# Moving one GpSimd weight split behind the row scatters, and the last batch's routing steps to slots 2, 3 and 5

**Profiler page.** How to read it: one execution, slowest core, us unless ns; L and a number is a source line. 1 busy time by engine, 2 the same in 40 slices (tenths; PEclk the granted TensorE clock), 3 DMA queues, 4 the chain that set the end, 5 groups by cost and what they waited for, 6 DMA issues and landing times.

```text
span 314.8 us, 6196 instructions
## 1 busy us (share of the span) xinstructions
PE 272.5 (87%) x1803; PEld 165.6 (53%) x1803; DVE 199.3 (63%) x666; ACT 188.1 (60%) x309; POOL 137.1 (44%) x179
## 2 busy tenths in 40 slices
PE   3699899999999999999991999989799899999700
PEld 1364444334544245443430422279699899999600
DVE  7859766986688896875472256184595445555336
ACT  2262587998778996789981488734245455555200
POOL 6210922661246344641487207523277744444600
PEclk9979799999999999999998799999799999999955
DMA  4300063011101101000111101123022332200173
GB/s 117 102 1 0 2 159 92 1 46 47 45 11 36 26 23 57 2 22 26 40 45 43 45 1 54 36 66 82 27 77 90 106 92 80 68 35 27 42 264 144
DMA packets 19927, 17.93 MB, mean 57 GB/s; under 512 B 4232, under 2 KB 16584, under 8 KB 19896
## 3 DMA queue, kind: packets, MB, share of 16 engines
q1 hardware_dynamic: 15656, 11.75, 13.5%
q0 software_dynamic: 2272, 4.72, 4.2%
q10 hardware_dynamic: 1968, 1.07, 1.1%
HBM read 10.75 MB, written 6.78 MB: 56 GB/s over the span
## 4 chain that ended last, share of the span: by engine, by line
PE 58%; DVE 13%; issue 10%; POOL 7%; ACT 5%; DMA 3%; SPq 2%; POOLq 0%; DVEq 0%; ACTq 0%
PE AV L1366 13%; PE S L1353 8%; PE R L1504 6%; ACT tanh L721 4%; POOL xrows L558 4%; PE R L1315 4%; PE R L1301 3%; PE AV L1491 2%; PE S L1472 2%; PE AV L1432 2%; PE R L1336 2%; PE R L1491 2%; PE S L1477 2%; PE S L1476 2%; PE S L1473 2%
## 5 line engine op out<-in xcount | busy, mean ns | idle before, releaser
L721 ACT ACTIVATE tanh<-S 128x1024 f32<-128x1024 f32 x128 | 123.5, 1027 | 32.9 <-PE S L1353 32.2
L1366 PE MATMUL AV<-tanh,gvz 128*32 128x512 f32 x512 | 69.2, 612 | 0.0
L632 POOL DMA_INDIRECT yrows<-proj,qkT x39 | 37.3, 958 | 38.7 <-DVE proj L1273 35.2
L1353 PE MATMUL S<-QA,KA 32*128 32x512 f32 x256 | 51.4, 498 | 3.0 <-ACT tanh L721 2.5
L748 ACT ACTIVATE sg<-S 128x344 f32<-128x344 f32 x39 | 17.8, 457 | 45.6 <-PE S L1477 45.6
L1264 DVE SCALAR_TENSOR_TENSOR hid<-sg,qkT,S 128x344 f32<-128x344 f32 x39 | 22.3, 572 | 32.9 <-ACT sg L748 32.7
L558 POOL DMA_INDIRECT xrows<-h2x,addr x32 | 31.3, 978 | 22.7 <-DVE h2x L1028 13.4
L1504 PE MATMUL R<-wd,hidT 128*128 (+1 forms) x234 | 33.3, 279 | 0.0
L1353 PEld LDWEIGHTS S<-QA,KA 32*128 32x128 f32 x256 | 21.5, 185 | 17.9 <-ACT tanh L721 11.3
L485 POOL TENSOR_TENSOR rstd<-ve,mhalf 128x4 f32<-128x4 f32 x12 | 12.5, 1044 | 40.0 <-DVE ve L820 39.9
L1504 PEld LDWEIGHTS R<-wd,hidT 128*128 128x128 f32 (+1 forms) x234 | 29.8, 195 | 0.2 <-issue 0.2
(11 more groups left out here) (200 smaller groups left out, 542.2 us busy)
## 6 DMA issues: line engine op xcount, KB each, us to landing
qkT<-xrows SPq DMA_DIRECT2D x39, 66.0 KB, 1.9
wraw<-in_L_ffn_Wg SPq DMA_DIRECT2D x8, 172.0 KB, 2.3
wraw<-in_L_ffn_Wu SPq DMA_DIRECT2D x8, 172.0 KB, 2.3
xin<-in_L_attn_x SPq DMA_DIRECT2D x4, 256.0 KB, 3.2
wd<-in_L_ffn_Wd SPq DMA_DIRECT2D x8, 128.0 KB
room<-yrows SPq DMA_DIRECT2D x4, 256.0 KB, 4.4
gvz<-yrows ACTq DMA_DIRECT2D x4, 256.0 KB, 4.9
out_x<-xin SPq DMA_DIRECT2D x4, 256.0 KB, 2.0
```

Of the source, the lines that this page charges most:

```text
L632: pool.indirect_dma_start(yrows, bass.IndirectOffsetOnAxis(ap=xg.bitcast(I32)[:, j % XRING, D:D + 1], axis=0), yv[:, j % YRING], None).the ...
L721: a.activation(tanh[:, n % 4], S[:, pr], ACT.Tanh, bias=-THRESHOLD * SHARPNESS, scale=SHARPNESS).then_inc(tanh_ready, 1)
L1353: last = mm(S[:, pr, u], KA[r0:r0 + 32, i, kt * P:(kt + 1) * P], QA[r0:r0 + 32, i, :], start=True, stop=True)
L1366: last = mm(AV[32 * lane:32 * lane + 32, :], gvz[:, kt, i, lane], tanh[:, n % 4, lane % 2], start=s == 0, stop=s == STEPS - 1)
```

**Timings so far.**

| | before |
|---|---|
| median of 3 executions | 317.54 us |
| the profiled execution's own time | 316.91 us |
| span in its trace | 314.8 us |
| TensorE busy | 272.5 us (87%) |
| VectorE / ScalarE / GpSimd busy | 199.3 / 188.1 / 137.1 us |
| chain that ended last: TensorE, VectorE, issue, GpSimd | 58%, 13%, 10%, 7% |
| TensorE's granted clock, 165 to 173.2 us / 173.2 to 182 us | 0.82 / 0.78 |
| the same, 182 to 203 us / 221.5 to 228 us / 228 to 245 us | 1.00 / 0.75 / 0.99 |
| value products of one step (L1366 x8), at 164.81 us / at 175.01 us | 1.07 / 1.94 us |
| TensorE idle in 221.5 to 228 us | 6.50 us less 4.38 us busy |

**Reference program.**

```python
h = _layernorm(x) * (1 + ca) + sa
x = x + ga * attn(h)             # 16 heads of 8, tanh of the scaled cosine in place of a softmax
h = _layernorm(x) * (1 + cb) + sb
logits = h @ Ws + bs             # 8 experts
topk_w, topk_idx = top_k(logits, 2); topk_w = softmax(topk_w)
y = (silu(h @ Wg[e]) * (h @ Wu[e])) @ Wd[e]      # F = 344
x = x + gb * sum over the two experts of topk_w * y
```

**Modification.** On GpSimd, in batch 2, `weights(11)` moves from ahead of the remaining scatters of batch 0, the residual of batch 2 and the scatters of batch 1 to behind them. ScalarE's `turn_w` of batch 1 stands at step 11 in place of 12. Among the expert slots, VectorE's steps of batch 3 stand at slots 2, 3 and 5 in place of 3, 5 and 7 (the steps that hang on `LAST_RANK` move with it), and TensorE's at the same slots, where it had them at 2, 4 and 6. GpSimd's `store_rows` of batch 3 stands ahead of scatter 4, before it was ahead of scatter 6.

```diff
-    TURN_W_STEPS = (0, 13, 12, 8)
+    TURN_W_STEPS = (0, 13, 11, 8)
...
-    LAST_CENTER, LAST_NORM, LAST_TURN, LAST_LOGIT, LAST_RANK = 0, 1, 3, 5, 7
+    LAST_CENTER, LAST_NORM, LAST_TURN, LAST_LOGIT, LAST_RANK = 0, 1, 2, 3, 5
...
             gated(3)
-            weights(11)
             store_rows(0, (1,))
             residual(2)
             store_rows(1, range(TOP))
+            weights(11)
...
-                if j == LAST_TURN - 1:
+                if j == LAST_TURN:
                     post(B - 1, 1)
-                if j == LAST_LOGIT - 1:
+                if j == LAST_LOGIT:
                     post(B - 1, 2)
-                if j == LAST_RANK - 1:
+                if j == LAST_RANK:
                     rank(B - 1)
```

**Forecast.** TensorE was taken to bound the kernel, with the change acting where it stands idle. From 317.5 us, 7.5 for batch 3's hole and its clock and 3 for the expert slots gave 307 us, range 303.5 to 310.5.

**Effect.** Faster: a run takes 3.7% less time than it did.

| | before | after |
|---|---|---|
| median, 4 executions each | 317.86 us (316.41 to 320.01) | 306.03 us (304.49 to 308.18) |
| the profiled execution's own time | 316.91 us | 304.49 us |
| span in its trace | 314.8 us | 302.4 us |
| TensorE busy | 272.5 us | 263.9 us |
| chain that ended last: TensorE, VectorE, ScalarE, issue, GpSimd | 58, 13, 5, 10, 7% | 62, 19, 7, 7, 0% |

The ratio of the times is 0.963, 95% interval 0.955 to 0.971: 11.8 us faster.

What follows compares the result with a forecast made beforehand.

Steps and rivals of the forecast that it cites:

- The main cause: Batch 3's 7.05 us TensorE hole: scatters ahead of the split bring h2 sooner, some 0.6 us remain; with clock 7.5 us.
- The clock behind the hole: Batch 3, after the hole: low clock goes; value products took 1.94 us against 1.07, transposes and scores 0.7 us more.
- ScalarE's earlier step: Batch 1's row weights, now near 148, for which the scatters pause before ending near 160; no separate gain given.
- The slots: Batch 3's steps among the expert slots: three waits shrink, a new hole counts against them, net about 3 us.
- TensorE's wait for VectorE's choice of experts at the rank: Expert slots: 1.46 us of wait, 0.65 us behind it; goes because two slots now lie between choice and rank.
- the wait for the first late tile: Late expert slots: tile loads come some 7 us sooner, so the 0.72 us at 245.66 goes.
- the new wait: Expert slots: the choice at slot 3 delays the next hidden product, a hole of 0.6 to 1.5 us.
- The third term: Expert slots, 221.5 to 228 us: most of the slow clock goes with the rank's wait, about 1.4 us.

Runs made afterwards that it cites:

- TensorE's steps moved alone: The kernel before with TensorE's last steps one slot later, at slots 3, 5 and 7, the other engines unmoved: 313.95 us, ratio 0.994.

**Why the prediction was right.**

The forecast was 307 us in a range of 303.5 to 310.5, 10.5 us under 317.54; measured were 306.03 us, from 317.86. The mechanism was right, but two of its terms were sized too large, and part of the closeness is luck (below).

**The main cause: GpSimd's queue held up batch 2's second norm, and with it TensorE in the middle of batch 3's attention.** Before, GpSimd stood 9.83 us on a weight split (the low part of an expert weight) that VectorE wasn't ready to feed, with twelve row scatters and a residual behind it, and so came to the norm's power (-0.5, of the variance) at 170.31 us, although its input was there at 164.2. VectorE's timeline in the kernel before shows both ends of the power, its input and what it releases:

```profile
164.00 0.17 DVE L820 TENSOR_SCALAR ve<-mv 128x4 f32<-128x4 f32 x1
...
171.47 1.72 DVE L985 SCALAR_TENSOR_TENSOR h2x<-h2x,rstd,mod 128x128 f32<-128x128 f32 x4 [6.00 <-POOL rstd L485]
```

TensorE stood idle for 7.05 us on the h2 that the last row makes. With the split moved behind the scatters and nothing else changed, the idle time was 1.03 us and the kernel took 309.2 us against 316.18, 7.0 us less; the whole change is 11.8 us against its own executions of the kernel before and 10.15 against the same 316.18. Two in-between places for the split confirm that the length of the queue is what counts: with eight scatters and the residual behind it the hole was 2.09 us, with eight scatters 1.04 us. The forecast had the power done near 165.3 us and 0.6 us of hole left; in the kernel after it was done at 163.6 in a trace whose batch 3 starts 1.7 us sooner, the same point. 1.04 us was left; of the 0.4 us too few, VectorE's product explains most: it ended 1.86 us behind the power where the forecast had 1.4. The part was forecast at 7.5 us and measured 6.90 us between the projections of batches 2 and 3.

**The clock behind the hole.** It was counted at about 1.6 us, from products of 1.94 us for 1.07 and 0.7 us for transposes and scores. With the hole filled by products of zeros and everything else late as before, the granted clock stayed at 1.00 and the stretch took 0.88 us less. So the terms as the forecast listed them, 6.45 us of hole and 1.6 us of clock, would be 8.0 us, which it had cut to 7.5 without saying why; the rows gave 6.0 and 0.9. The clock was the more mis-sized of the two: TensorE's longer instructions were added up as if the steps behind them had no slack. They had some. Counted from the start of the transposes, the first products ended at 3.70 us in the kernel before and at 2.10 with the hole filled, 1.60 apart as counted; the second products began at 4.43 and 3.55, only 0.88 apart, because at full clock TensorE waits for ScalarE's tanh in between. The Trainium skill, "TensorE: Matmul & The Clock Gate", Part 1, says that the array's clock is halved or full according to how busy TensorE has been. The traces agree: a granted clock of 0.82 over the hole and 0.78 over the 8.80 us behind it when TensorE was busy 1.20 us of the hole's 8.20, and 1.00 in both when it was busy 7.24 us.

**ScalarE's earlier step was worth nothing.** The forecast let the row weights of batch 1 come earlier and start the scatters sooner. With the step left at 12 the eight scatters ended at the same place of the stage, 0.66 us ahead of batch 2's projection in both traces. The row weights stand behind VectorE's address conversion, and that lasted in both until about the time at which step 12 is ready as well (conversion until 150.68 us, ScalarE's step until 150.95 us with the step at 12), because it took 1.93 us in place of 0.17 where GpSimd's residual ran beside it (last section). Nor would earlier scatters have paid: after the change the power waits 3.09 us for its input as it is.

**The slots: 3 us forecast, 3.8 us in the traces, 3.1 us in time with the slots moved alone.** The forecast took away three costs, TensorE's wait for VectorE's choice of experts at the rank, the low clock behind that wait, and the wait for the first late tile, and set a new wait against them. All went the right way. Before, TensorE stood 1.46 us at the rank and 0.65 us behind it, so that this slot took 4.62 us against an ordinary 2.1; after, the rank waits for nothing. In its place stands the new wait that was forecast at 0.6 to 1.5 us: the choice of experts still holds VectorE for 2.9 us, and TensorE waits 0.73 us for the hidden product behind it and 0.26 us ahead of the next slot, which makes a slot of 3.59 us. So the distance between choice and rank saved 1.0 us net. The wait for the first late tile went as forecast: its load starts 31.54 us after batch 3's projection, before 38.89, which is 7.35 us sooner, and the slot that took 3.32 us takes 2.09, another 1.2 us.

**The third term, the clock behind the rank's wait, isn't fixed.** The slot behind the wait took 3.35 us in the kernel before, 1.3 us over an ordinary one. But in five traces of kernels that have this very wait (1.46 and 0.65 us, within 0.04), the clock fell in three, those of the kernel before, of the hole filled, and of the split ahead of eight scatters (3.56 us in the last), and stayed up in two: of the split moved alone and of the split ahead of eight scatters and the residual (2.08 us in both). Over the 6.5 us from the rank on, the granted clock was 0.74 in each of the three and 1.00 in the two, with TensorE busy 5.81 to 5.85 us in all five. Those 1.3 us are a cost of some executions. In the three traces without the rank's wait (the kernel after, the slots moved alone, TensorE's steps moved alone) the clock stayed up, which is what one would expect if the wait makes the fall, but three traces are few. The 1.3 us stood in the sum as a sure 1.4. Where the clock stayed up anyway, with the split moved alone, moving the slots as well took the last part from 108.24 to 106.36 us, 1.9 us; against the kernel before, whose profiled execution had the low clock, it was 3.8. That the forecast's 3 us meets the 3.1 us in time, between these two, is partly luck: nothing in the forecast said how many executions have the low clock.

**What is left of the 11.8 us.** The middle and the last part give 6.90 + 3.78 = 10.7 us in the two profiled executions, and the remaining 1.7 us of their spans arise ahead of batch 2's projection, where the change does nothing. There the granted clock was 0.83 from 10 to 20 us and from 30 to 40 us in the one and 1.00 in the other. Over the eight traces of this study the head of the kernel, up to batch 2's projection, takes 158.84 to 161.99 us. The spread is all there by batch 1's projection (120.67 to 123.74 us), ahead of every edit; from there to batch 2's it is 38.17 to 38.26 us in all eight. The three traces whose clock was 1.00 up to 40 us are the three with the shortest heads. The kernel before by itself ranged from 313.7 to 320.16 us in 25 executions. So 10 to 11 us can be traced to the change; the rest of the medians' difference is no larger than what the head varies by in itself.

**What to carry to other kernels.**

An engine with a fixed order of work should not stand on an input that comes late while ready work is behind it: look for the longest "idle before" of the helper engine, ask what stands behind it in its queue, and follow that to a hole of the engine that sets the time. The move needs only to reach the point where the next input is the limit: going behind the last eight scatters as well brought nothing here. When TensorE waits for a choice made on VectorE, moving the reader later removes that wait but not the block of work: the next product in VectorE's order then waits in its place, at half the price here.

**What the runs showed of the hardware.**

**A small VectorE conversion ended only with a GpSimd sum that ran beside it.** VectorE's timeline in the kernel after:

```profile
145.66 0.22 DVE L1046 TENSOR_REDUCE slot<-slotm 128x8 f32<-128x64 f32 x1
145.91 1.93 DVE L1047 CAST addr<-slot 128x8 int32<-128x8 f32 x1
147.75 0.16 DVE L1027 TENSOR_SCALAR h2x<-th 128x4 f32<-128x4 f32 x1
```

GpSimd's in the same kernel:

```profile
145.52 0.96 POOL L558 DMA_INDIRECT xrows<-h2x,addr  x1 [0.30 <-issue]
146.50 1.30 POOL L538 TENSOR_TENSOR xb<-xin,gab 128x512 f32<-128x512 f32 x1
```

The conversion of eight numbers per partition took 1.93 us and ended at 147.84, just behind GpSimd's sum of 128x512 elements (146.50 to 147.80). It was so in the three traces in which that sum fell there (the kernel after, the split moved alone, the split ahead of eight scatters): 1.93 us each. In the five in which the sum stood later, the same instruction took 0.17 us. It began 0.59 us ahead of the sum, beside a scatter, so the scatter could be suspected as well. The kernel with the split ahead of eight scatters and the residual settles that: there the conversion also began 0.39 us into a scatter, but GpSimd stood idle behind that scatter, and the conversion took 0.17 us. GpSimd's row and VectorE's:

```profile
147.31 0.96 POOL L558 DMA_INDIRECT xrows<-h2x,addr  x1 [0.30 <-issue]
```

```profile
147.70 0.17 DVE L1047 CAST addr<-slot 128x8 int32<-128x8 f32 x1
```

How an instruction that needs 0.17 us can be held by one that starts 0.59 us after it stays open. The kernel before has a second case: VectorE's conversion of an expert weight (L1102, 128x344) took 1.51 us at 138.23, beside GpSimd's sum of 128x1024 elements (L510, 137.46 to 139.54), and 0.33 us elsewhere; it is 1.50 or 1.51 us in all eight traces. Overlap alone does not do it: where the same conversion began 0.02 us ahead of another GpSimd operation of 128x512 elements (60.99 us) or 0.16 us ahead (89.97 us), it kept to 0.34 and 0.33. The Trainium skill, "GPSIMD Engine Reference", section 8, says that GpSimd shares its SBUF interfaces with VectorE and that they contend in some VectorE modes. The rows agree as far as time goes. That it is the shared interface was not tried by itself. Here it cost what ScalarE's earlier step could have brought to the scatters, and nothing of the time, since the scatters were early enough.

**Short waits can cost clock, and not in every execution.** Behind idle times of 1.03 to 1.04 us the products kept to 1.06 us in three traces; behind one of 2.09 us the granted clock was 0.70 over the next 5.6 us; behind the pair of 1.46 and 0.65 us at the rank it was 0.74 over 6.5 us in three traces and 1.00 in two. The Trainium skill, "TensorE: Matmul & The Clock Gate", Part 1, says of the ramp at a kernel's start that it is "run-variable". The heads here, 3.15 us apart with the same instructions on TensorE, agree with that, and the five traces with the rank's wait show such a difference in the middle of a kernel too.
